# Both trailing layer norms ahead of the first full pass, and the shifted-copy transfers at the head of the pass

## The diff under test

`x_shifted` of a sequence is filled at the head of SyncE's next pass and not at the end of its own. The statistics, scales and normalisation of sequences 14 and 15 both come between the filling pass and the first full pass. The first gains are counted on the semaphore of the projection weights, whose users now wait for the full count, and GpSimd splits the first x before it makes the first low part of the weights.

```diff
@@ SyncE
-                    def one_pass(l, b, x_follows=True, next_wo=False, rest=False, next_ffn=False, shift=True):
+                    def before(b):
+                        return (b - 1) % B if isinstance(b, int) else b - 1
+
+                    def one_pass(l, b, x_follows=True, next_wo=False, rest=False, next_ffn=False, ffn=True):
                         n = l * B + b
+                        if ffn:
+                            shift_x(n - 1, before(b))
                         if x_follows:
                             fetch_x(l, b + 2)
...
-                        if shift:
-                            shift_x(n, b)
...
-                        sp.dma_start(qk_gain[:, i, :], T[name][0:1, :].broadcast_to((P, BD))).then_inc(c_ld, 16)
+                        sp.dma_start(qk_gain[:, i, :], T[name][0:1, :].broadcast_to((P, BD))).then_inc(wa_ld, 16)
...
-                    one_pass(0, 0)
+                    one_pass(0, 0, ffn=False)
                     one_pass(0, 1)
...
-                    one_pass(DEPTH - 1, B - 2, x_follows=False, shift=False)
+                    one_pass(DEPTH - 1, B - 2, x_follows=False)
@@ GpSimd
-                        if l:
-                            pool.wait_ge(wa_ld, l * (16 * N_WA) + 16)
+                        pool.wait_ge(wa_ld, (l + 1) * (16 * N_WA))
...
-                            if last_norm and s == 2:
-                                ln_scales(pool, B - 1)
...
+                    split_x(0)
                     low_part(0, 0, 0)
-                    split_x(0)
                     low_part(0, 0, 1)
-                    pool.wait_ge(c_ld, 96)
+                    pool.wait_ge(c_ld, 64)
...
                     one_pass(0, -1, ffn=False)
                     ln_scales(pool, B - 2)
+                    ln_scales(pool, B - 1)
                     one_pass(0, 0, ffn=False)
-                    one_pass(0, 1, last_norm=True)
+                    one_pass(0, 1)
@@ ACT
-                        act.wait_ge(wa_ld, l * (16 * N_WA) + 16)
+                        act.wait_ge(wa_ld, (l + 1) * (16 * N_WA))
...
-                    act.wait_ge(c_ld, 96)
+                    act.wait_ge(c_ld, 64)
                     one_pass("first", 0, 0, ffn=False)
+                    ln_normalise(act, B - 2)
+                    ln_normalise(act, B - 1)
                     one_pass("loop", 0, 0, ffn=False)
-                    ln_normalise(act, B - 2)
                     one_pass("loop", 0, 1, new_ffn=0)
-                    ln_normalise(act, B - 1)
@@ DVE
                     one_pass("first", 0, 0, ffn=False, output=False, front=0)
                     ln_statistics(dve, B - 2)
+                    ln_statistics(dve, B - 1)
                     one_pass("loop", 0, 0, ffn=False, output=False, front=0)
-                    ln_statistics(dve, B - 1)
                     one_pass("loop", 0, 1, output=False, new_ffn=0, front=0)
```

More of the change, by code:

```diff
@@ L1347, in layer_gains, with one_pass @@
                         nc.gpsimd.tensor_tensor(sing[:, u, :, :, hi], sin0[:, :, :, hi], g2(lo), ALU.mult).then_inc(gains, 2)
-                    def one_pass(l, b, front=True, ffn=True, last_front=False, new_front=False, x_follows=True,
-                                 last_norm=False):
+                    def one_pass(l, b, front=True, ffn=True, last_front=False, new_front=False, x_follows=True):
                         n = l * B + b
```

## What the kernel has to compute

```python
x = _layernorm(x + _L0_attn_ref(x, ...))     # 16 heads, relative positions
x = _layernorm(x + _L0_ffn_ref(x, ...))      # the six layers below
x = _layernorm(x + _L1_attn_ref(x, ...))
x = _layernorm(x + _L1_ffn_ref(x, ...))      # 8 experts, top 2

def _L0_ffn_ref(x, ...):
    for i in range(6):
        x = attn_layer(shift_tokens(x), Wqkv[i], q_scale[i], k_scale[i], Wo[i]) + x
        x = ffn_layer(shift_tokens(x), ln_g[i], ln_b[i], W1[i], b1[i], W2[i], b2[i]) + x
    return x

def shift_tokens(t):       # the second half of the channels comes from the token before
    a, s = jnp.split(t, 2, -1)
    s = jnp.pad(s, ((0, 0), (1, 0), (0, 0)))[:, :-1]
    return jnp.concatenate([a, s], -1)

def attn_layer(x, Wqkv, qs, ksc, Wo):
    q, k, v = heads(x @ Wqkv)                # 16 heads of 64
    q, k = rotary(l2norm(q) * qs), rotary(l2norm(k) * ksc)
    return merge(local_attention(q, k, v)) @ Wo      # windows of 32
```

## Baseline

| | |
|---|---|
| measured time, median of 3 | 5215.83 us (5213.88 to 5216.26) |
| the profiled execution's own time | 5213.88 us |
| its span in the profile | 5212.1 us |
| PE busy | 4805.9 us (92%) |
| DVE busy | 3829.6 us (73%) |
| GpSimd (POOL) busy | 3445.5 us (66%) |
| ACT busy | 3284.1 us (63%) |
| stage of the six layers, from its first instruction to its last rotation | 1139 to 4374 us |

### Profiler output for the unedited kernel

The page is one execution under the profiler, slowest core; times in us unless marked ns, Lnnn a source line. Parts: engine busy times, 40 slices in busy tenths (PEclk is TensorE's granted clock), DMA queues, the critical chain, the costliest instruction groups (busy, mean ns, idle before and its releaser), DMA issues. The chain is left out here.

```text
span 5212.1 us, 207179 instructions
## 1 busy us (share of the span) xinstructions
PE 4805.9 (92%) x84978; PEld 3972.3 (76%) x84978; DVE 3829.6 (73%) x7791; ACT 3284.1 (63%) x6212; POOL 3445.5 (66%) x2250
## 2 busy tenths in 40 slices
PE   6999999989999999999999999999999998788879
PEld 4888888867888778778887788778877886455557
DVE  4777777768887778778887788778877885555543
ACT  2333333337777777777777777777777775566664
POOL 1221222239999999999999899999999996222212
PEclk8999999999999999999999999999999999889889
DMA  1000000013222322232223322232223222000000
GB/s 45 8 8 8 8 8 8 8 41 83 68 69 66 88 69 68 68 87 71 68 69 79 74 69 68 71 85 68 69 72 73 68 69 52 1 0 0 0 0 17
DMA packets 422079, 254.04 MB, mean 49 GB/s; under 512 B 201104, under 2 KB 418734, under 8 KB 420799
## 3 DMA queue, kind: packets, MB, share of 16 engines
q1 hardware_dynamic: 415008, 234.97, 19.0%
q10 hardware_dynamic: 6688, 13.45, 0.8%
HBM read 25.08 MB, written 4.25 MB: 6 GB/s over the span
## 5 line engine op out<-in xcount | busy, mean ns | idle before, releaser
L1311 POOL TENSOR_TENSOR b_rnorm<-b_ss,neghalf 128x16 f32<-128x16 f32 x384 | 1118.4, 2912 | 34.8 <-DVE b_ss L1840 34.0
L1307 POOL TENSOR_TENSOR b_rot<-b_t 128x1024 f32<-128x1024 f32 x384 | 909.9, 2370 | 94.0 <-DVE b_t L1829 91.3
L1827 DVE TENSOR_TENSOR b_t<-psum,b_cosg 128x1024 f32<-128x1024 f32 x384 | 469.6, 1223 | 486.6 <-ACT b_sq L1687 480.6
L1316 POOL TENSOR_TENSOR b_qk<-b_rot,b_rnorm 128x1024 f32<-128x1024 f32 x384 | 731.6, 1905 | 55.7 <-POOL b_rnorm L1311 0.9
L1433 PE MATMUL psum<-b_w_hi,b_xT_parts 128*128 128x512 f32 x1152 | 527.0, 457 | 27.3 <-issue 18.1
L1687 ACT ACTIVATE b_sq<-psum 128x1024 f32<-128x1024 f32 x384 | 392.1, 1021 | 231.1 <-PE psum L1438 230.6
L475 POOL TENSOR_TENSOR a_k_diag<-a_k_parts,a_head_rows 128x1024 fp32r<-128x1024 f32 x64 | 119.9, 1896 | 569.4 <-PE psum L622 530.3
L1834 DVE TENSOR_REDUCE b_ss_floor<-b_sq 128x16 f32<-128x1024 f32 x384 | 464.3, 1209 | 0.0
L1438 PE MATMUL psum<-b_w_hi,b_xT_parts 128*128 128x512 f32 x1152 | 458.8, 398 | 0.0
L1434 PE MATMUL psum<-b_w_lo,b_xT_parts 128*128 128x512 f32 x1152 | 456.0, 396 | 0.8 <-issue 0.8
L1520 PE MATMUL psum<-shared,b_oT 128*128 128x128 f32 x3072 | 425.9, 282 | 0.8 <-ACT b_oT L1705 0.8
(11 more groups left out here) (269 smaller groups left out, 11932.4 us busy)
## 6 DMA issues: line engine op xcount, KB each, us to landing
b_v_win<-b_v SPq DMA_DIRECT2D x2304, 65.0 KB
b_v_win<-b_v SPq DMA_DIRECT2D x1152, 32.5 KB
oa<-XR SPq DMA_DIRECT2D x1024, 2.0 KB
xcur<-X SPq DMA_DIRECT2D x111, 128.0 KB, 4.3
shared<-in_L_ffn_Wqkv_dram ACTq DMA_DIRECT2D x6, 1536.0 KB
b_x_shifted<-X SPq DMA_DIRECT2D x96, 64.0 KB
b_x_shifted<-X SPq DMA_DIRECT2D x96, 63.5 KB
shared<-in_L_ffn_Wo_dram SPq DMA_DIRECT2D x10, 256.0 KB, 3.7
```

The costliest lines, as they stand in the source:

```text
L1307: nc.gpsimd.tensor_tensor(rot[:, i, :, :], t1[:, i, :, :], t2[:, i, :, :], ALU.add).then_inc(rot_done, 1)
L1311: nc.gpsimd.tensor_tensor(rnorm[:, i, :], ss[:, i, :], neghalf[:, :], ALU.pow).then_inc(rn_done, 1)
L1316: nc.gpsimd.tensor_tensor(qk[:, i, :, :], rot[:, i, :, :], rnorm[:, i, :, None].broadcast_to((P, 16, BD)), ALU.mult).then_inc(qk_done, 1)
L1827: nc.vector.tensor_tensor(t14, x4, tab(cosg, slice(0, BD), BD), ALU.mult)
```

## On the chip

Change in run time: +0.56%.

| | before | after |
|---|---|---|
| median, 5 runs each on the same chip | 5213.88 us (5205.78 to 5216.26) | 5240.99 us (5237.91 to 5249.04) |
| the profiled execution's own time | 5213.88 us | 5245.58 us |
| its span in the profile | 5212.1 us | 5243.8 us |

The ratio is 1.0056, 95% interval 1.0042 to 1.007: slower by 27 us, with about 22 to 36 inside the interval.

A forecast was written before the change was run, and what follows sets the result against it. GpSimd, busy 654.28 of 700 us in the loops, was taken to bound the six local-attention layers; 9.5 + 1.5 - 0.9 + 0.3 + 2 + 1, about 13 us, gave 5229 us, range 5219 to 5243.

The forecast's parts named there:

- the shifted copy: Loops of the local-attention stage: a slightly later loop head adds 0 to 4 us to DVE's waits for `x_shifted`; 2 in the sum.
- The first boundary: Between filling pass and first full pass: ACT's early normalisations wait for GpSimd's scales, GpSimd's next sum at 1195, 9.5 us lost.
- the way to no slowdown: At this boundary engines run ahead, hiding most loss; separate normalisations had cost GpSimd a few us; about 5219 us; same 0.33.
- Scores late: Behind the first boundary: scores and maxima start late as well, about 1.5 us more may follow.
- the clock: TensorE idles longer and may run at the lower clock for a moment; 1 us in the sum.
- The start of the stage: Start of the local-attention stage: the weight casts start later, costing about 0.3 us, an estimate.
- The scales that fall away later: In the later pass where GpSimd was full, 0.9 us of scales falls away, a gain.

## Review

### Why the prediction named the right side and missed the size

It forecast 5229 us, 13 us more than the median it started from; measured were 5240.99, which is 27 us more than the kernel before (5213.88). The time lies inside the stated range of 5219 to 5243, and slower was the likeliest outcome, but half of the loss wasn't in the sum.

The kernel is slower for two causes. The larger is that SyncE's way back to the head of its loop over the layers now lies ahead of the three transfers of `x_shifted`: with the transfers moved and nothing else the kernel took 5230.48 us against 5212.48, 18 us more. The other is that ACT's normalisations stand ahead of its squares at the first boundary: with the transfers left in place and all the rest of the change, start of the stage included, it took 5224.78 us, 12 us more. In the trace of the changed kernel 9.1 us are lost at this boundary and 2.0 at the start of the stage.

**The main cause of the miss: the shifted copy.** The prediction said that the three transfers keep their place in SyncE's sequence and that only the loop's edge moves past them, worth 0 to 4 us. The order is indeed unchanged, but SyncE has a loop over the sequences inside a loop over the layers, and the two edges have different prices. At the inner loop's edge SyncE's gap ahead of the transfers went from about 0.25 to 0.7 us, and GpSimd lost about 1 us in the twelve passes of layer 0. At the edge of the loop over layers SyncE issues nothing for 3.1 to 3.8 us. Before, that gap came behind the transfers; now it comes ahead of them, DVE's statistics start that much later (waits of 3.3 to 4.6 us became 6.2 to 8.1 in layers 1 to 4), and GpSimd, busy for 93% of the stretch from 1300 to 2000, has little reserve: it fell 3.3 to 3.9 us further behind at that place in each of layers 1 to 4 and won back at most 1.6 us of it. In the whole changed kernel, but with SyncE's loop over the layers written out, the gap ahead of the transfers in layer 1 was 0.37 us in place of 3.57 and the time 5226.01 us. So the term set at 2 us measures about 18 us (9 to 22), and the edge of the outer loop carries most of it. A part stays open: the changed kernel also lost 3.5 us in the last layer, which SyncE enters without that jump.

The gap's own cause is shown only in part. It vanishes with the loop over the layers; fixed addresses came with that, so the jump and the work with registers behind it aren't separated. In all four such gaps of the changed kernel one or two packets of the instruction queue q14 arrive, and at four of its inner edges none, for example:

```profile
q14 instruction: 1, 0.01, 0.8%
```

That is the queue's row for 1800.1 to 1803.66. It fits what the Trainium skill says in "Runtime: NRT & Kernel Launch", section "Instruction fetch mechanics": a taken branch to a target outside the two pages held on the engine stalls until the page has been fetched. Here the body of the inner loop is one pass with some 40 transfers, and that of the outer loop holds four more passes behind it. But a packet of q14 also arrived between 1799.0 and 1799.5 in the kernel with that loop written out, where no gap followed, so the packets alone don't show a stall. That they belong to SyncE isn't shown either.

**The first boundary: right in its chain and its size.** The chain was: ACT can't normalise before GpSimd's scales; the second norm follows through GpSimd and ACT; the squares, the rotation and GpSimd's next addition (its sum of the fifth step) come behind. Forecast was this sum at 1195; it came at 1195.39. That the clock time fits so closely is partly luck: the stage began 1.33 us earlier in this trace and ran 2.03 us late by then. In place of the 9.5 us, 9.1 were lost there beyond that delay. A kernel in which ACT alone normalises one sequence early, with DVE and GpSimd untouched, showed the same 6.26 us of idle GpSimd and took 5222.73 us against 5212.48. That refutes the way to no slowdown, that the engines run so far ahead that most is hidden: they had run ahead in the kernel before, and the early normalisation is what stopped ACT from doing so. In that kernel 8.5 us were lost by its third sum behind the boundary, and 8.3 were still lost at the end of layer 0.

**Scores late, and the clock.** Set at 1.5 and 1 us, 2.5 together. The next two sums of GpSimd lost another 1.3 us (11.09 becoming 12.40, counted from the start of the stage), and 1.9 in the kernel with the transfers left in place. TensorE may have a part in that, which isn't separated: stretches of the kernel after, with busy PE, PEld, DVE, ACT, POOL and then the granted clock:

```profile
1184.00:1192.00 8.00, 0.00 (x0) 0.00 (x0) 0.24 (x2) 4.46 (x11) 3.15 (x5) 0.50 0.00 0
1192.00:1196.00 4.00, 2.61 (x60) 2.28 (x62) 3.10 (x4) 3.49 (x6) 0.60 (x1) 0.50 0.05 12
1196.00:1205.00 9.00, 8.97 (x233) 7.35 (x220) 6.95 (x14) 4.58 (x8) 7.78 (x4) 0.95 0.24 58
```

TensorE did nothing from 1180 to 1193. The granted clock was still 1.00 up to 1181 and 0.50, the 1.2 GHz level, from 1184 to 1196; from 1197 on it was 1.00 again, the 2.4 GHz level. In the kernel before, all three stretches ran at 1.00, for example:

```profile
1192.00:1196.00 4.00, 3.66 (x59) 2.87 (x57) 3.22 (x7) 3.94 (x8) 4.00 (x3) 1.00 0.32 77
```

**The start of the stage.** Set at 0.3 us, measured 2.03. ACT's casts of the weights now wait for the gains' transfers and begin at 1143.47, 5.67 us after the stage's first instruction instead of 0.02, and everything up to the first rotation follows: the first sum is 17.03 us behind the start of the stage instead of 15.00. In the kernel before, the casts were done early and ACT's copy of the turned x waited for other transfers until 1145.89, 6.76 us into the stage; now that copy stands behind the casts on the same engine and comes at 1146.59, 8.79 us into it.

**The scales that fall away later.** Set at minus 0.9 us. In the changed kernel the lateness fell by only 0.36 us across that pass (12.24 to 11.88) and was back at 12.53 a pass later. With the transfers left in place it fell from 13.01 to 12.15 and on to 11.8, and stayed there to the end of layer 0. So the term was about right by itself, and in the changed kernel the later transfers took it up again.

### What to carry to other kernels

When an edit moves work across the edge of a loop, list every loop whose edge it crosses and read the gap at each edge in the issuing engine's own timeline; an inner edge, where the gap grew by half a microsecond, says nothing of the outer one (3.1 to 3.8 us here). Put what others wait for ahead of the jump and what nobody waits for behind it. At a pipeline boundary, work that waits for the slowest engine must not stand ahead of the work that feeds this engine: one such wait on ACT emptied GpSimd for 6 us, and in a stage that GpSimd fills to 93% hardly any of it came back. The trace of the kernel before already shows the gap at the outer edge, 3.2 to 3.4 us, behind the transfers.

### What the runs showed of the hardware that was not expected

- Where SyncE's loop over the layers goes back to its head, it issues nothing for 3.1 to 3.8 us, in all twenty such places of the five kernels that have this loop. At the edge of the inner loop, with its body of one pass, the gap ahead of the moved transfers is 0.7 us, and with the outer loop written out 0.4 us at the same place as the 3.6. Whether it is the jump, the instructions to be fetched or registers set at the head isn't shown.
- TensorE, idle from 1180 to 1193, came back at a granted clock of 0.50 and had 1.00 again from 1197, at a place where the kernel before has 1.00 throughout.
